# Selective scan: the end of the softplus summed by TensorE in PSUM, and a product with B moved in every second half

## The diff under test

Before, the softplus is max(raw, 0) + log(1 + d) - lost, with d = exp(-|raw|) and lost = ((1 + d) - 1) - d, the rounding error of 1 + d. VectorE computed lost and then the difference, in two operations. Now VectorE writes max(raw, 0) + log(1 + d) into PSUM, ScalarE makes 1 - (1 + d), and TensorE adds d and then that value on top of it in the same bank, by two matmuls with the identity. The steps behind it stand one state later. Of the products with B, GpSimd takes 7 of 16 in the first half of the channels and 6 in the second, where VectorE takes state 7 as well.

```diff
@@ -19,6 +19,7 @@
 CH = L // NCH
 HCH = CH // 2
 ON_POOL = (1, 3, 5, 7, 9, 11, 13)
+ON_POOL_BY_HALF = (ON_POOL, (1, 3, 5, 9, 11, 13))
 
 
 SUB = 448
@@ -493,6 +494,7 @@
         stk = sb("stk", [96, 2, CH], BF16)
         decay = sb("decay", [P, CH])
         total = sb("total", [P, CH])
+        one = sb("one", [P, CH])
         cs = sb("cs", [P, NST, CH])
         bs = sb("bs", [P, len(ON_POOL), CH])
         a = sb("a", [P, AR, CH])
@@ -509,7 +511,7 @@
         h_ready, state_saved = sem("h_ready"), sem("state_saved")
         g_ready, g_summed, y_added = sem("g_ready"), sem("g_summed"), sem("y_added")
         raw_ready, abs_ready, exp_ready, log_ready = sem("raw_ready"), sem("abs_ready"), sem("exp_ready"), sem("log_ready")
-        total_ready, one_ready, lost_ready = sem("total_ready"), sem("one_ready"), sem("lost_ready")
+        total_ready, one_ready, less_ready = sem("total_ready"), sem("one_ready"), sem("less_ready")
         sum_ready, du_ready, delta_ready = sem("sum_ready"), sem("du_ready"), sem("delta_ready")
         xd_ready, xs_ready, hi_ready, mid_ready = sem("xd_ready"), sem("xs_ready"), sem("hi_ready"), sem("mid_ready")
         less_hi, less_mid, stk_ready = sem("less_hi"), sem("less_mid"), sem("stk_ready")
@@ -522,23 +524,25 @@
             return q, r // NST, r % NST
 
         def pooled(i):
-            return i % NST in ON_POOL
+            return i % NST in ON_POOL_BY_HALF[i // NST % 2]
+
+        EACH = [len(s) for s in ON_POOL_BY_HALF]
 
         def pool_items(i):
-            return i // NST * len(ON_POOL) + sum(n < i % NST for n in ON_POOL)
+            ph, n = divmod(i, NST)
+            return ph // 2 * sum(EACH) + (ph % 2) * EACH[0] + sum(m < n for m in ON_POOL_BY_HALF[ph % 2])
 
         def dve_items(i):
             return i - pool_items(i)
 
+        pool_list = [i for i in range(NI) if pooled(i)]
+        own_list = [i for i in range(NI) if not pooled(i)]
+
         def pool_item(p):
-            ph, r = divmod(p, len(ON_POOL))
-            return ph * NST + ON_POOL[r]
-
-        own_ns = [n for n in range(NST) if n not in ON_POOL]
+            return pool_list[p]
 
         def dve_item(d):
-            ph, r = divmod(d, len(own_ns))
-            return ph * NST + own_ns[r]
+            return own_list[d]
 
         def chunk(q):
             c, k = divmod(q, 4)
@@ -559,8 +563,8 @@
             return a[:, dve_items(i) % AR, :], slot[:, i % 2, 0:CH]
 
         SPLITS = ((0, WIDE), (WIDE, CH))
-        RAW_AT, ABS_AT, LOG_AT, TOTAL_AT, ONE_AT, LOST_AT, DELTA_AT = 0, 1, 2, 3, 4, 5, 6
-        XD_AT, HI_AT, MID_AT, LOW_AT = 8, 9, 11, 13
+        RAW_AT, ABS_AT, LOG_AT, TOTAL_AT, ONE_AT, SUM_AT, DELTA_AT = 0, 1, 2, 3, 3, 5, 7
+        XD_AT, HI_AT, MID_AT, LOW_AT = 9, 10, 12, 14
 
         with nc.Block() as block:
 
@@ -590,8 +594,17 @@
                     wait(pe, delta_ready, t)
                     for lo, hi in SPLITS:
                         m = pe.matmul(prep[:, lo:hi], w["dtproj"][32:41, chunk(q)[0], half * P:half * P + P], xs[32:41, lo:hi],
-                                      start=True, stop=True)
+                                      start=True, stop=False, skip_group_check=True)
                     m.then_inc(raw_ready, 1)
+
+                def softplus_part(t, step):
+                    part, ready = ((decay, total_ready), (one, less_ready))[step]
+                    pe.wait_ge(ready, t + 1)
+                    for lo, hi in SPLITS:
+                        m = pe.matmul(prep[:, lo:hi], w["ident"][:, :], part[:, lo:hi], start=False, stop=(step == 1),
+                                      skip_group_check=True)
+                    if step == 1:
+                        m.then_inc(sum_ready, 1)
 
                 def spread(i):
                     q, half, n = at(i)
@@ -617,6 +630,8 @@
                 less(0, 0, hi_ready, less_hi)
                 less(1, 0, mid_ready, less_mid)
                 raw_delta(0)
+                softplus_part(0, 0)
+                softplus_part(0, 1)
                 spread(0)
                 for i in range(NI + SUM_LAG):
                     if i + 1 < NI and not pooled(i + 1):
@@ -626,6 +641,8 @@
                         t = 2 * q + half + 1
                         if n == RAW_AT and t < 2 * NQ:
                             raw_delta(t)
+                        if SUM_AT <= n < SUM_AT + 2 and t < 2 * NQ:
+                            softplus_part(t, n - SUM_AT)
                         if half == 0 and q + 1 < NQ:
                             if n == XD_AT:
                                 project(q + 1)
@@ -657,19 +674,19 @@
 
                 def softplus_exp(t):
                     act.wait_ge(raw_ready, t + 1)
-                    wait(act, lost_ready, t)
+                    wait(act, sum_ready, t)
                     act.activation(decay[:, :], prep[:, 0:CH], ACT.Abs).then_inc(abs_ready, 1)
                     act.wait_ge(abs_ready, t + 1)
                     act.activation(decay[:, :], decay[:, :], ACT.Exp, scale=-1.0).then_inc(exp_ready, 1)
 
                 def softplus_log(t):
                     act.wait_ge(exp_ready, t + 1)
-                    wait(act, sum_ready, t)
                     act.activation(total[:, :], decay[:, :], ACT.Ln, bias=1.0).then_inc(log_ready, 1)
 
                 def one_more(t):
-                    act.wait_ge(total_ready, t + 1)
-                    act.activation(prep[:, 0:CH], decay[:, :], ACT.Identity, bias=1.0).then_inc(one_ready, 1)
+                    act.activation(one[:, :], decay[:, :], ACT.Identity, bias=1.0).then_inc(one_ready, 1)
+                    act.wait_ge(one_ready, t + 1)
+                    act.activation(one[:, :], one[:, :], ACT.Identity, bias=1.0, scale=-1.0).then_inc(less_ready, 1)
 
                 def keep_delta(t):
                     act.wait_ge(du_ready, t + 1)
@@ -732,17 +749,8 @@
             def _(dve):
                 def softplus_total(t):
                     dve.wait_ge(log_ready, t + 1)
-                    dve.scalar_tensor_tensor(out=total[:, :], in0=prep[:, 0:CH], scalar=0.0, in1=total[:, :],
+                    dve.scalar_tensor_tensor(out=prep[:, 0:CH], in0=prep[:, 0:CH], scalar=0.0, in1=total[:, :],
                                              op0=ALU.max, op1=ALU.add).then_inc(total_ready, 1)
-
-                def softplus_lost(t):
-                    dve.wait_ge(one_ready, t + 1)
-                    dve.scalar_tensor_tensor(out=prep[:, 0:CH], in0=prep[:, 0:CH], scalar=-1.0, in1=decay[:, :],
-                                             op0=ALU.add, op1=ALU.subtract).then_inc(lost_ready, 1)
-
-                def softplus_sum(t):
-                    dve.wait_ge(lost_ready, t + 1)
-                    dve.tensor_tensor(prep[:, 0:CH], total[:, :], prep[:, 0:CH], ALU.subtract).then_inc(sum_ready, 1)
 
                 def weigh_input(t):
                     q, half = divmod(t, 2)
@@ -792,8 +800,6 @@
                     dve.tensor_scalar(y[:, half, :], u[:, half, :], w["Dsum"][:, half:half + 1], None, ALU.mult).then_inc(y_added, 1)
                 dve.memset(state[:, :, :], 0.0)
                 softplus_total(0)
-                softplus_lost(0)
-                softplus_sum(0)
                 weigh_input(0)
                 for i in range(NI):
                     q, half, n = at(i)
@@ -806,9 +812,6 @@
                     if t < 2 * NQ:
                         if n == TOTAL_AT:
                             softplus_total(t)
-                        if n == LOST_AT:
-                            softplus_lost(t)
-                            softplus_sum(t)
                         if n == DELTA_AT:
                             weigh_input(t)
                 add_sums(2 * NQ - 1)
@@ -850,7 +853,7 @@
                         if n in ON_POOL:
                             r = ON_POOL.index(n)
                             if q:
-                                sync.wait_ge(pool_dbu_ready, pool_items(last + n) + 1)
+                                sync.wait_ge(pool_dbu_ready, pool_items(last + n if pooled(last + n) else last - NST + n) + 1)
                             sync.dma_start(bs[:, r, :], scratch[q % 2, n:n + 1, :].to_broadcast([P, CH])).then_inc(b_loaded[r], 16)
                         if q:
                             sync.wait_ge(g_ready, last + n + 1)
```

## What the kernel has to compute

```python
delta = jax.nn.softplus(delta + delta_bias[None, :, :, None])
dbu = delta * u
def step(hst, inp):
    d_l, dbu_l, b_l, c_l = inp
    hst = jnp.exp(d_l[..., None] * A) * hst + dbu_l[..., None] * b_l[:, :, None, :]
    y = jnp.einsum('bkdn,bkn->bkd', hst, c_l)
    return (hst, y)
```

## The kernel as it stood

| what | value |
|---|---|
| median of 3 runs | 11330.66 us (11309.87 to 11345.18) |
| profiled execution | 11351.22 us, span 11349.5 us |
| TensorE busy | 8869.8 us (78%) |
| VectorE busy | 8277.9 us (73%) |
| ScalarE busy | 4995.3 us (44%) |
| GpSimd busy | 6259.3 us (55%) |
| scan, VectorE (L788), both forms | 2127.4 + 1640.9 us, 2048 items |
| product with C, GpSimd (L832) | 3748.1 us |
| product with B, GpSimd (L825) | 1664.2 us, 896 items |
| product with B, VectorE (L769) | 1106.2 us, 1152 items |

### Profiler output for the unedited kernel

How to read it: one execution, slowest core, us unless ns; L and a number is a source line. 1 busy time by engine, 2 the same in 40 slices (tenths; PEclk the granted TensorE clock), 3 DMA queues, 4 the chain that set the end, 5 groups by cost and what they waited for, 6 DMA issues and landing times. The chain is left out here.

```text
span 11349.5 us, 116058 instructions
## 1 busy us (share of the span) xinstructions
PE 8869.8 (78%) x31896; PEld 4966.4 (44%) x31896; DVE 8277.9 (73%) x8821; ACT 4995.3 (44%) x9467; POOL 6259.3 (55%) x3784
## 2 busy tenths in 40 slices
PE   6777767777777777677777799898989796777777
PEld 2333333333333333333333799755454544444434
DVE  7999979999879999799998211162627273876867
ACT  4555535555445555355554010263545452333344
POOL 5999949999859999499998000101010101432523
PEclk8999989999989999899999899898988897666677
DMA  3333323333233333233332000273645444000000
GB/s 109 112 100 105 115 84 100 112 117 101 83 112 110 100 106 115 83 100 113 117 100 83 37 0 0 97 209 116 176 152 146 163 129 137 3 12 14 0 14 6
DMA packets 315716, 1045.97 MB, mean 92 GB/s; under 512 B 36709, under 2 KB 52397, under 8 KB 309942
## 3 DMA queue, kind: packets, MB, share of 16 engines
q1 hardware_dynamic: 315290, 1041.42, 29.3%
HBM read 835.63 MB, written 205.65 MB: 92 GB/s over the span
## 5 line engine op out<-in xcount | busy, mean ns | idle before, releaser
L832 POOL TENSOR_TENSOR sc_g<-sc_h,sc_cs 128x784 f32<-128x784 f32 x2048 | 3748.1, 1848 | 243.3 <-DVE sc_h L788 209.3
L611 PE MATMUL sc_ps_y<-sc_g,ident 128*128 128x392 f32 x8192 | 3306.5, 542 | 112.3 <-DVE y L761 103.5
L611 PEld LDWEIGHTS sc_ps_y<-sc_g,ident 128*128 128x128 f32 x8192 | 1590.7, 208 | 1336.6 <-issue 446.1
L788 DVE TENSOR_TENSOR_SCAN sc_h<-sc_a,sc_state,sc_slot 128x784 f32<-128x784 f32 x1152 | 2127.4, 1847 | 49.6 <-ACT sc_a L683 8.8
L825 POOL TENSOR_TENSOR sc_dbu<-sc_du,sc_bs 128x784 f32<-128x784 f32 x896 | 1664.2, 1857 | 92.6 <-DVE sc_du L751 92.6
L788 DVE TENSOR_TENSOR_SCAN sc_h<-sc_slot,sc_state,sc_dbu 128x784 f32<-128x784 f32 x896 | 1640.9, 1831 | 29.8 <-POOL sc_dbu L825 28.6
L602 PE MATMUL sc_slot<-sc_stk,w_sel 96*128 96x512 bf16 (+1 forms) x2304 | 615.5, 351 | 1236.3 <-DVE sc_h L788 1236.0
L683 ACT ACTIVATE sc_slot<-sc_delta,w_A 128x784 f32<-128x784 f32 x896 | 822.0, 917 | 1220.8 <-DVE sc_h L788 1218.8
L769 DVE TENSOR_TENSOR sc_slot<-sc_du,sc_slot 128x784 f32<-128x784 f32 x1152 | 1106.2, 960 | 129.5 <-PE sc_slot L602 129.4
L683 ACT ACTIVATE sc_a<-sc_delta,w_A 128x784 f32<-128x784 f32 x1152 | 1074.5, 936 | 6.1 <-DVE sc_h L788 3.0
L602 PEld LDWEIGHTS sc_slot<-sc_stk,w_sel 96*128 96x128 bf16 x2304 | 145.7, 98 | 1936.1 <-DVE sc_h L788 1802.7
(11 more groups left out here) (302 smaller groups left out, 12931.1 us busy)
## 6 DMA issues: line engine op xcount, KB each, us to landing
sc_cs<-scan_rows SPq DMA_DIRECT2D x1024, 392.0 KB, 3.7
sc_bs<-scan_rows SPq DMA_DIRECT2D x448, 392.0 KB, 4.7
similarities<-ra_grown SPq DMA_DIRECT2D x112, 784.0 KB, 4.6
rb_prob<-similarities SPq DMA_DIRECT2D x112, 784.0 KB, 5.3
similarities<-ra_grown SPq DMA_DIRECT2D x112, 588.0 KB, 5.0
rb_prob<-similarities SPq DMA_DIRECT2D x112, 588.0 KB, 4.9
ex_up<-in_w SPq DMA_DIRECT2D x16, 1024.0 KB, 9.7
ex_down<-in_w SPq DMA_DIRECT2D x16, 1024.0 KB, 7.4
```

The costliest lines, as they stand in the source:

```text
L611: m = pe.matmul(ps_y[:, j, 0:HCH], w["ident"][:, :], g[:, i % GR, j * HCH:(j + 1) * HCH], start=(n == 0), stop=(n == NST - 1))
L788: dve.tensor_tensor_scan(h[:, i % HR, order], decays[:, order], inputs[:, order], state[:, k, s:s + 1], ALU.mult, ALU.add).then_inc(h_read ...
L832: pool.tensor_tensor(g[:, i % GR, :], h[:, i % HR, :], cs[:, n, :], ALU.mult).then_inc(g_ready, 1)
```

## Expected

The prediction took the scan as bound by VectorE and GpSimd almost alike, VectorE still setting the end. VectorE's 186 us less 30 us of waiting gave 156 us saved: 11,175 us, range 11,110 to 11,265 us.

## On the chip

Run time went down by 1.1%.

The changed kernel takes 11,209.28 us (median of 4 runs, 11,198.89 to 11,224.01) against 11,329.24 us for the kernel before (4 runs beside it): ratio 0.9894, 95% interval 0.9877 to 0.9912, 120 us less. The time lies in the range that was given, 34 us above the point.

The account below looks back on a forecast made before the run.

Parts of the forecast that it names:

- A gain needs work taken from both engines: In the scan, VectorE (288.39 of 300 us busy) and GpSimd (287.22) wait for each other, so both must lose work.
- GpSimd following from its slack: GpSimd, idle 1.8 us per unit, loses 928 ns per unit; its slack falls 0.53 to 1.3 us, VectorE still sets the end.
- The price of the moved product: One more product with B on VectorE in every second unit, counted at its own length of 960 ns.
- TensorE's term: Two sums add 3.7 us per unit on TensorE; VectorE waits some tenths more per unit for B's spread, 30 us in all.
- The strongest way to the other side: Both sums stand ahead of a spread, VectorE waits in full: 2.2 us per unit, 290 in all, 11,620 us; slower had 0.06.
- VectorE's term: VectorE loses two softplus steps (957 and 979 ns) and gains half a product: 1456 ns less per unit, 186 us over 128.
- The term for waiting: VectorE's added waiting for the spread of B behind TensorE's matmuls, 30 us in all, taken off the 186 us.

## Looking back

### Why the prediction was right in direction and range, and where its sum was off

"The scans" here are the time from the first scan instruction of an image to the end of its last, summed over the four images: 5557.0 us in the kernel before, 5441.7 us in the changed one, taken from the traces.

**The main cause.** The kernel got faster because two operations of VectorE per unit (16 states of one half of the channels) went to TensorE and ScalarE. With that part alone, all products with B left where they were, the kernel took 11,143.49 us against 11,319.14 us, 176 us less (ratio 0.9836, 0.9818 to 0.9854), and the scans 5376.6 us. The second part, the product given from GpSimd to VectorE in every second unit, made the kernel slower: put alone into the kernel before, it took 11,413.63 us, 94 us more (1.0075, 1.0056 to 1.0094). The whole change, at 11,209.28 us (0.9894, 0.9877 to 0.9912), is the first part less some 60 us of the second. The first part also puts the later steps of the softplus one state later; what that alone does wasn't tested.

**"A gain needs work taken from both engines": this step failed.** It was read from two busy shares that are nearly the same, VectorE 288.39 and GpSimd 287.22 of 300 us. In the kernel before VectorE set the pace and GpSimd followed it: VectorE waited for GpSimd 28.6 us in all the scans, and with GpSimd's busy time cut from 957.14 to 919.11 us in 1000 by the moved product alone, the time rose. With the softplus part alone GpSimd came near to being the limit, busy 986.92 of 1000 us, but VectorE waited for it only 84.1 us in all, and the cure cost more than that. The prediction's arithmetic, VectorE 1456 ns lighter per unit and GpSimd following from its slack, gave the right order of size because it counted the product as VectorE's burden too.

**The price of the moved product came out near by luck.** It was put in at its own length, 480 ns per unit or 61 us; in the changed kernel it cost 65 us of scans. Two terms were left out, and they cancel. With the product gone from GpSimd, VectorE waited for it 53 us less. And the place of the product was dear: VectorE's product needs B spread by TensorE, and state 7 puts that spread between the two new sums in TensorE's queue. With state 13 moved in its place, the same work for both engines, the scans took 5387.8 us instead of 5441.7, and the time was 11,145.19 us, no better than with no product moved. So 54 us were the place. Waits of VectorE account for 44.6 of these: 29.6 for the spread and 15.0 for the saved states of ScalarE. Most of the other 9 is overlap that a wait takes away, shown below: 162 scans are followed by a wait with state 13, 245 with state 7.

**TensorE's term, some 30 us, came out near, by another way than the prediction had it.** It was to be more waiting for the spread of B behind two sums of 3.7 us a unit. The sums took 3.9 us, and VectorE's waits for the spread grew by 20 us, from 129.4 to 149.6. But it wasn't the sums alone that made them grow: with the softplus part alone, sums included, these waits were 104.6 us (there VectorE waits longer for GpSimd, which hides a part), and with state 13 moved 120.0. With the sums cut to two columns each, which leaves out the last two steps of the softplus for the other 782, the scans got 22.5 us shorter (0.7 to 8.4 us in an image). That is a balance: the waits behind the sums went, but TensorE then stood idle longer ahead of the projection, its product that prepares the next chunk, and ran it at a lower clock, 4.52 us at a granted clock of 0.61 instead of 2.83 us at 1.00. The strongest way to the other side, both sums waited for in full at 2.2 us a unit, didn't come. The whole sums held TensorE 302 us longer than the cut ones (456 against 154 us, all units), yet beside them its additions of the products took 155 us less (3113.3 against 3268.8), at a mean granted clock of 0.94 against 0.91 (100 to 6080 us): the sums paid for about half of themselves there.

**The uneven gain.** Where the next chunk runs along columns, the projection reads u with a stride of 56 elements. Chunks whose next projection reads along rows got 3.1 us shorter, the others 0.7. VectorE's waits for the spread show it: in a chunk of the first kind they fell from 1.4 to 0.2 us, in the other they rose from 3.0 to 4.7 (means of the fifth to the fourteenth chunk, from the traces). The first thought was that the strided projection (5.94 us, against 2.83) eats the gain. With the projection read in memory order in both kernels, the transposed order of its input left out, the change was worth 108 us of scans, now evenly spread (1.5 and 1.8 us a chunk), with the strided read 115; so the strided read is a cost of its own, some 100 us in either kernel, and not where the gain went. State 7's place shows in just those chunks: moving state 13 instead took them from 87.3 to 85.4 us and left the others at 83.3.

**Where the sum was off.** The prediction had 186 us of lighter VectorE less 30 us of waiting, 156; the scans got 115 us shorter. (It read 160 instructions of GpSimd in 300 us where the row has 159, which changes nothing.) VectorE's term was too large. From start to start the two removed operations took 1.88 us, not the 1.94 of their lengths, and the added product 0.99, not 0.96; and the softplus of the first unit of each image runs ahead of the scans: 124 of the 128 units and 64 products make 170 us. The term for waiting was too small: the waits grew by 38 us (TensorE 20, ScalarE 15, GpSimd 3), and a wait costs overlap besides. In the changed kernel a scan with no wait behind it, and one with a wait:

```profile
2389.78 1.85 DVE L796 TENSOR_TENSOR_SCAN sc_h<-sc_a,sc_state,sc_slot 128x784 f32<-128x784 f32 x1
2391.55 1.83 DVE L796 TENSOR_TENSOR_SCAN sc_h<-sc_slot,sc_state,sc_dbu 128x784 f32<-128x784 f32 x1
...
2394.28 1.85 DVE L796 TENSOR_TENSOR_SCAN sc_h<-sc_a,sc_state,sc_slot 128x784 f32<-128x784 f32 x1
2396.89 0.98 DVE L777 TENSOR_TENSOR sc_slot<-sc_du,sc_slot 128x784 f32<-128x784 f32 x1 [0.77 <-PE sc_slot L615]
```

The first one's successor starts 1.77 us after it; the second one's starts 2.61 us after it, 0.77 of them waited, which leaves 1.84. In the kernel before 142 scans are followed by a wait, in the changed one 245. Taken so from the start times, without the waits, the scan instructions grew by 10 us and the product of delta and u by 4. That makes 170 less 38 less 14, 118 us, and 3 are left open.

### What to carry to other kernels

Two engines that are both 96% busy needn't both be limits: the one may be held by the other, and only a run that eases one of them alone tells which sets the pace. Time the parts of a change apart before they are bundled; here the balancing part took back a third of the gain. When work is moved to an engine that needs a third one to feed it, look at where the feeding instruction lands in that third engine's queue: the same work at another place was worth 54 us.

### What the runs showed of the hardware that was not expected

TensorE's clock sets a part of VectorE's waits. In the kernel before, TensorE waited 3.25 us for a scan ahead of a projection that reads along rows, and the matmuls that came next ran at a granted clock of 0.50:

```profile
2309.90 0.83 PE L602 MATMUL sc_slot<-sc_stk,w_sel 96*128 96x512 bf16 x2 [3.25 <-DVE sc_h L788]
2310.53 2.82 PE L611 MATMUL sc_ps_y<-sc_g,ident 128*128 128x392 f32 x4
2313.28 4.06 PE L575 MATMUL sc_prep<-u,w_xproj 128*40 128x392 f32 x8
```

The next two fences are busy time by engine, with the granted clock third from the end, over those matmuls in the kernel before and over the same projection in the changed kernel:

```profile
2309.90:2313.30 3.40, 3.40 (x7) 1.39 (x7) 3.40 (x3) 1.14 (x3) 3.32 (x2) 0.50 0.00 0
2313.30:2317.30 4.00, 4.00 (x10) 1.14 (x9) 3.96 (x3) 1.90 (x4) 3.45 (x3) 0.69 0.00 0
```

```profile
2274.60:2277.40 2.80, 2.80 (x10) 0.88 (x9) 2.76 (x3) 1.50 (x2) 2.80 (x3) 1.00 0.00 0
```

A granted clock of 0.50 is the 1.2 GHz level, 1.00 the 2.4 GHz level; the projection of the kernel before had 0.69, so a part of it at either level, and the same eight matmuls took 4.06 and 2.83 us. It is the sums that made the projection faster: the 32 projections along rows took 3.86 us on the mean before, 3.19 in the changed kernel, and 3.89 with the sums cut to two columns, although the two operations were out of VectorE's queue there as well. VectorE's wait for the spread behind such a projection goes the same way: 1.37, 0.17 and 1.10 us (means of the fifth to the fourteenth chunk). The Trainium skill, "TensorE: Matmul & The Clock Gate", section "What's actually happening", says that "the default state is throttled, and activity releases the throttle"; by that rule the clock falls after such idle time, and these rows agree.

The projection with a stride of 56 elements took 5.94 us in every kernel that has it, in the changed one at a granted clock of 1.00; in memory order the same eight matmuls took 2.83 us at that clock. The Trainium skill, "SBUF — State Buffer", section "Door 1: The DMA port swizzle (why `[64,N]` ≈ `[32,N]`)", says that each access that crosses to a new 16-byte line pays a penalty; the factor of 2.1 between these two rows agrees in kind.
